# An adaLN attention and expert kernel whose opening stage is rewritten: loads from two queues, waits per load, order tables of its own

**Profile.** One profiled execution on the slowest core, in us unless ns is written; L12 is line 12 of the kernel. 1 busy time (PEld: TensorE's weight loads), 2 busy tenths in 40 slices (PEclk: granted clock), 3 DMA queues, 4 the chain that ended last, 5 costly groups with the idle time before them and its releaser, 6 DMA issues.

```text
span 1039.0 us, 21080 instructions
## 1 busy us (share of the span) xinstructions
PE 996.1 (96%) x5428; PEld 834.6 (80%) x5428; DVE 797.3 (77%) x2042; ACT 666.8 (64%) x1370; POOL 543.3 (52%) x622
## 2 busy tenths in 40 slices
PE   4899999999999999999999999998999999999997
PEld 3788888888888888888888888886777777777775
DVE  4788788688788778888867887886987777777764
ACT  2666666466667556666736766665867767767654
POOL 4554553454454345545444544531866666666654
PEclk9999999999999999999999999999999999999999
DMA  9000000000000000000000000003836536536530
GB/s 296 2 1 0 0 0 1 1 0 0 0 0 0 0 0 0 0 0 0 0 0 1 1 0 0 0 1 78 173 93 145 118 88 145 117 87 144 125 78 11
DMA packets 30375, 44.30 MB, mean 43 GB/s; under 512 B 3169, under 2 KB 12929, under 8 KB 29953
## 3 DMA queue, kind: packets, MB, share of 16 engines
q1 hardware_dynamic: 30336, 43.86, 18.3%
HBM read 41.23 MB, written 2.62 MB: 42 GB/s over the span
## 4 chain that ended last, share of the span: by engine, by line
PE 80%; DVE 9%; issue 4%; ACT 3%; POOL 2%; DMA 2%; SPq 0%; DVEq 0%; POOLq 0%; ACTq 0%
PE mixed L339 23%; PE turned L1242 11%; PE scores L339 10%; PE turned L339 8%; PE scores L1230 7%; PE scores L1232 6%; PE scores L1231 6%; PE project L339 6%; DVE probs L624 3%; DVE pT_hl L643 2%; DVE probs L921 1%; DVE probs L916 1%; ACT L1140 1%; DMA qT_hl<-flat_out 1%; DMA qT<-in_L_attn_Wo_dram 1%
## 5 line engine op out<-in xcount | busy, mean ns | idle before, releaser
L339 PE MATMUL mixed<-pT_hl,v_hl 128*128 128x512 f32 (+3 forms) x1152 | 283.0, 363 | 11.1 <-DVE pT_hl L643 11.1
L1007 ACT ACTIVATE pT_hl<-turned 128x512 fp32r<-128x512 f32 (+3 forms) x384 | 184.0, 489 | 116.9 <-PE turned L1242 105.9
L473 POOL TENSOR_SCALAR probs<-probs,rtotal 128x512 f32<-128x512 f32 (+6 forms) x224 | 165.4, 743 | 156.5 <-DVE rtotal L630 154.7
L558 POOL TENSOR_TENSOR pT_hl<-probs,pT_hl 128x512 fp32r<-128x512 f32 x136 | 175.9, 1294 | 109.1 <-ACT pT_hl L1112 108.7
L643 DVE TENSOR_TENSOR pT_hl<-turned,pT_hl 128x512 fp32r<-128x512 f32 (+3 forms) x384 | 206.6, 552 | 18.6 <-ACT pT_hl L1007 15.4
L339 PEld LDWEIGHTS mixed<-pT_hl,v_hl 128*128 128x128 f32 x1152 | 185.3, 189 | 41.6 <-DVE pT_hl L643 21.3
L999 ACT ACTIVATE probs<-probs,nmax 128x512 f32<-128x512 f32 (+6 forms) x224 | 160.2, 716 | 35.2 <-DVE nmax L624 35.2
L624 DVE CUSTOM_DVE_ANT_0 probs<-scores,fence 128x512 f32<-128x512 f32 (+6 forms) x224 | 152.2, 683 | 38.1 <-PE scores L1232 35.9
L1242 PE MATMUL turned<-eye,probs 128*128 128x128 f32 x1152 | 175.1, 274 | 0.1
L1242 PEld LDWEIGHTS turned<-eye,probs 128*128 128x128 f32 x1152 | 138.6, 140 | 28.1 <-DVE pT_hl L643 3.5
L1230 PE MATMUL scores<-kT_hl,qT_hl 128*128 128x512 f32 (+5 forms) x384 | 138.3, 360 | 2.7 <-DVE nmax L624 1.9
(11 more groups left out here) (146 smaller groups left out, 1384.4 us busy)
## 6 DMA issues: line engine op xcount, KB each, us to landing
qT_hl<-flat_out SPq DMA_DIRECT2D x16, 512.0 KB, 5.9
kT_hl<-flat_out SPq DMA_DIRECT2D x16, 512.0 KB, 7.3
wo_hl<-flat_out SPq DMA_DIRECT2D x16, 512.0 KB, 6.4
arena<-flat_out SPq DMA_DIRECT2D x16, 512.0 KB, 6.6
x<-in_L_attn_x_dram SPq DMA_DIRECT2D x4, 512.0 KB, 7.8
out_dram<-x SPq DMA_DIRECT2D x8, 256.0 KB, 2.3
w<-in_L_ffn_Wg_dram SPq DMA_DIRECT2D x1, 1024.0 KB, 6.7
w<-in_L_ffn_Wu_dram SPq DMA_DIRECT2D x1, 1024.0 KB, 7.1
```

Source lines behind the costliest of these rows:

```text
L339: mm = pe.matmul(to, left[a], right[c], start=first and n == 0, stop=last and n == 2)
L473: pool.tensor_scalar(probs[:, at], probs[:, at], rtotal[:, i:i + 1], 1.0, ALU.mult, ALU.mult)\
L558: pool.tensor_tensor(act_hl[:, LO, z, :], hf[:, r, :], f32(act_hl[:, HI, z, :]), ALU.subtract)\
L1007: act.activation(pT_hl[:, HI, s % RING, at], turned[s % 2][:, at], ACT.Copy).then_inc(p_high, 1)
```

**Timings so far.**

| what | value |
|---|---|
| time, median of 3 runs (lowest to highest) | 1040.6 us (1039.91 to 1041.58) |
| profiled execution: its time, its span | 1040.82 us, 1039.0 us |
| busy in the span: PE, DVE, ACT, POOL | 996.1, 797.3, 666.8, 543.3 us |
| PE busy, share of the span | 96% |
| issue and DMA in the chain that ended last | 4% and 2% |
| granted TensorE clock, mean | 0.997 |
| loaded by one issue: Wg, Wu, Wd of the experts | 1024 KB each |
| loaded by one issue: Wq, pe, Wo, and x of one batch row | 512 KB each |

**Computes.**

```python
mod = (silu(c) @ wmod).reshape(4, 6, 1, -1)
sa, ca, ga, sb, cb, gb = (mod[:, j] for j in range(6))
ga, gb = ((2 * (g >= 0) - 1) * maximum(abs(g), 0.25) for g in (ga, gb))
h = layernorm(x) * (1 + ca) + sa
q = (h @ Wq + bq).reshape(4, 1024, 8, 128) + pe
k, v = split(h @ Wkv + bkv, 2); k = k + pe
x = x + ga * (softmax(causal(q @ k.T / sqrt(128))) @ v).reshape(4, 1024, 1024) @ Wo
h = layernorm(x) * (1 + cb) + sb
x = x + gb * (shared(h) + routed(h))        # 32 experts, 8 chosen, weights Wg, Wu, Wd
```

**Modification.** The opening no longer goes through the lists of `turn_row` but through its own: `PE_START`, `DVE_START`, `ACT_START`. SyncE loads c, x in two halves, wmod, Wq (first head apart), Wo and the other rows of x; ScalarE's queue loads eye, Wkv, pe, the biases and the mask. Most of them have semaphores of their own. The statistics and the inverse deviation are taken by halves. Of the six modulation products the first two have their own bank, signal and copy; the vectors of the gates follow after the normalisation. ScalarE and VectorE split the normalised rows and the first head's queries. Wo is loaded into the space of the expert weight Wd and split last, behind the opening's last maximum, and the expert weights are loaded only behind that split.

```diff
@@ -94,6 +94,16 @@
             ("exp", 0)]
 POOL_TAIL = [("rstd", 0), ("weights", 0), ("x", 0), ("x", 1), ("query", 0), ("query", 1), ("weights", 1), ("norm", 3),
              ("norm", 2), ("norm", 1), ("norm", 0)]
+
+PE_START = [("x", 0), ("x", 1), ("project", 0), ("keys", 0), ("keys", 1), ("project", 1), ("values", 0), ("score", 3),
+            ("score", 2), ("values", 1), ("score", 1), ("score", 0), ("score", 7)]
+DVE_START = [("x", 0), ("x", 1), ("gates", 0), ("x_low", 0), ("x_low", 1), ("query", 0), ("k_sum", 0), ("q_low", 0),
+             ("k_sum", 1), ("k_low", 0), ("query", 1), ("k_low", 1), ("q_low", 1), ("max", 3), ("v_low", 0), ("max", 2),
+             ("inverse", 3), ("v_low", 1), ("inverse", 2), ("max", 1), ("max", 0), ("inverse", 1), ("inverse", 0),
+             ("max", 7), ("wo_low", 0)]
+ACT_START = [("x", 0), ("x_high", 0), ("x", 1), ("x_high", 1), ("q_high", 0), ("k_high", 0), ("k_high", 1),
+             ("q_high", 1), ("v_high", 0), ("exp", 3), ("v_high", 1), ("exp", 2), ("exp", 1), ("exp", 0),
+             ("wo_high", 0)]
 
 OLD_ROW = {"turn", "apply", "wo", "low", "high", "out", "y"}
 RING = 3
@@ -189,7 +199,7 @@
         oT_hl = arena[:, :].rearrange("p (a h t) -> p a h t", a=2, h=HEADS)
         w3_hl = arena[:, 0:6 * UNITS * P].rearrange("p (a m u n) -> p a m u n", a=2, m=3, u=UNITS)
         xn = yT[:, :, :].rearrange("p u (k e) -> p (u k) e", e=P)
-        wo = qT[:, :].rearrange("p (h e) -> p h e", h=HEADS)
+        wo = w3[:, 2, 0:HEADS, :]
         kT = hT
         wmod = probs[:, 0:6 * P]
...
@@ -353,28 +369,30 @@
                 return scores[PLACE[i] % 2][:, score_span(i)]
             return probs[:, PROB_AT[i]:PROB_AT[i + 1]]
 
+        def mod_ps(j):
+
+            return mixed if j <= SCALE_A else project
+
         def is_first(t):
             return isinstance(t, int) and t == 0
 
-        ATTN_IN = 16 * 7
+        ATTN_IN = 16 * 4
         block = ctx.enter_context(nc.Block())
 
         @block.sync
         def _(sp):
             sp.dma_start(cT[:, 0, :], c_in).then_inc(c_loaded, 16)
             xd = x_in.rearrange("b (n p) e -> b p n e", p=P)
-            sp.dma_start(x[:, 0:BLOCKS, :], xd[0]).then_inc(x_first, 16)
+            for u in range(2):
+                sp.dma_start(x[:, 4 * u:4 * u + 4, :], xd[0, :, 4 * u:4 * u + 4, :]).then_inc(x_half[u], 16)
             sp.dma_start(wmod, wmod_in).then_inc(mod_in, 16)
-            sp.dma_start(eye[:], eye_in).then_inc(eye_loaded, 16)
-            sp.dma_start(wkv[:], Wkv).then_inc(attn_in, 16)
-            sp.dma_start(wq[:], Wq.rearrange("e (h d) -> e h d", h=HEADS)).then_inc(attn_in, 16)
-            sp.dma_start(peT[:], pe_in).then_inc(attn_in, 16)
-            sp.dma_start(mask, mask_in).then_inc(attn_in, 16)
-            sp.dma_start(bqT[:], bq).then_inc(attn_in, 16)
-            sp.dma_start(bkvT[:], bkv).then_inc(attn_in, 16)
-            sp.dma_start(wo[:], Wo.rearrange("(h d) e -> d h e", h=HEADS)).then_inc(attn_in, 16)
+            wq_by_head = Wq.rearrange("e (h d) -> e h d", h=HEADS)
+            sp.dma_start(wq[:, 0:1, :], wq_by_head[:, 0:1, :]).then_inc(wq_first, 16)
+            sp.dma_start(wq[:, 1:, :], wq_by_head[:, 1:, :]).then_inc(wq_rest, 16)
+            sp.dma_start(wo, Wo.rearrange("(h d) e -> d h e", h=HEADS)).then_inc(wo_in, 16)
             for b in range(1, BATCH):
                 sp.dma_start(x[:, b * BLOCKS:(b + 1) * BLOCKS, :], xd[b]).then_inc(x_rest, 16)
+            sp.wait_ge(wo_split, 1)
             sp.wait_ge(padded, 1)
             for m, (many, one) in enumerate(((Wg, Wg_s), (Wu, Wu_s))):
                 sp.dma_start(w3[:, m, 0:PAIRS, :], many).then_inc(ffn_in, 16)
@@ -438,16 +456,18 @@
             pool.memset(minus_half[:], -0.5).then_inc(pool_setup, 1)
             pool.sem_inc(q_split, CREDIT)
             pool.sem_inc(act_split, CREDIT)
+            pool.memset(fence[:, 0:TOKENS - P], 0.0)
             pool.wait_ge(pool_setup, 1)
+            pool.wait_ge(first_step, 3)
+            pool.tensor_tensor(rstd[:, 0:4], var_eps[:, 0:4], minus_half[:, 0:4], ALU.pow).then_inc(first_rstd, 1)
             pool.wait_ge(ln_step, 3)
-            pool.tensor_tensor(rstd[:], var_eps[:], minus_half[:], ALU.pow).then_inc(rstd_done, 1)
-            pool.wait_ge(attn_in, ATTN_IN)
-            pool.wait_ge(eye_loaded, 16)
+            pool.tensor_tensor(rstd[:, 4:], var_eps[:, 4:], minus_half[:, 4:], ALU.pow).then_inc(rstd_done, 1)
+            pool.wait_ge(wkv_in, 16)
             pool.tensor_scalar(wkv_hl[:, HI, :], wkv[:], 1.0, 1.0, ALU.mult, ALU.mult).then_inc(pool_setup, 1)
             pool.wait_ge(pool_setup, 2)
             pool.tensor_tensor(wkv_hl[:, LO, :], wkv[:], f32(wkv_hl[:, HI, :]), ALU.subtract).then_inc(pool_setup, 1)
-            pool.memset(fence[:, 0:TOKENS - P], 0.0)
-            pool.tensor_scalar(fence[:, TOKENS - P:], mask, -1.0, 1.0, ALU.mult, ALU.mult).then_inc(pool_setup, 1)
+            pool.wait_ge(attn_in, ATTN_IN)
+            pool.wait_ge(wq_first, 16)
 
             def weights(n, h):
 
@@ -499,8 +519,7 @@
 
                 for what, i in POOL_TAIL:
                     if what == "rstd":
-                        if not is_first(b):
-                            rstd_of(b)
+                        rstd_of(b)
                     elif what == "x":
                         split_x(b, i)
                     elif what == "weights":
@@ -570,7 +589,14 @@
                     if more and p == 9:
                         split_x2(t + 1, (u + 1) % 2)
 
-            prepare(0)
+            weights(0, 0)
+            pool.tensor_scalar(fence[:, TOKENS - P:], mask, -1.0, 1.0, ALU.mult, ALU.mult).then_inc(pool_setup, 1)
+            pool.wait_ge(wq_rest, 16)
+            pool.wait_ge(q_mm, 2)
+            weights(1, 1)
+            for what, i in POOL_TAIL:
+                if what == "norm":
+                    norm(0, i)
             with pool.Fori(0, BATCH - 1) as b:
                 heads(b)
                 prepare(b + 1)
...
-            dve.wait_ge(c_exp, 1)
-            dve.tensor_scalar(cT[:, 2, :], cT[:, 1, :], 1.0, None, ALU.add).then_inc(dve_setup, 1)
-            dve.wait_ge(dve_setup, 1)
-            dve.reciprocal(c_inv[:], cT[:, 2, :]).then_inc(dve_setup, 1)
-            dve.wait_ge(dve_setup, 2)
-            dve.tensor_tensor(cT[:, 3, :], cT[:, 0, :], c_inv[:], ALU.mult).then_inc(dve_setup, 1)
...
-            def mod_vectors():
...
+            def mod_copy(first, last):
+                return dve.tensor_copy(mod[:, :, first:last].rearrange("p b j -> p j b"),
+                                       mod_ps(first)[:, first * BATCH:last * BATCH].rearrange("p (j b) -> p j b", b=BATCH))
+
+            def first_mod():
                 dve.wait_ge(mod_mm, 1)
-                dve.tensor_copy(mod[:].rearrange("p b j -> p j b"),
-                                project[:, 0:6 * BATCH].rearrange("p (j b) -> p j b", j=6)).then_inc(dve_setup, 1)
+                mod_copy(SHIFT_A, SCALE_A + 1).then_inc(dve_setup, 1)
                 dve.wait_ge(dve_setup, 4)
+                dve.tensor_scalar(mod[:, :, SCALE_A], mod[:, :, SCALE_A], 1.0, None, ALU.add).then_inc(dve_setup, 1)
+                dve.wait_ge(dve_setup, 5)
+                ln_mod_of(0)
+
+            def other_mod():
+                dve.wait_ge(mod_mm, 2)
+                mod_copy(GATE_A, GATE_F + 1).then_inc(dve_setup, 1)
+                dve.wait_ge(dve_setup, 6)
 
...
+            def first_statistics(u, step):
+
+                at = slice(4 * u, 4 * u + 4)
+                dve.wait_ge(x_half[u], 16)
+                for k in range(4 * u, 4 * u + 4):
+                    last = dve.bn_stats(stats[:, k, :], x[:, k, :])
+                last.then_inc(step, 1)
+                dve.wait_ge(step, 1)
+                for k in range(4 * u, 4 * u + 4):
+                    last = dve.bn_aggr(mv[:, k, :], stats[:, k, :])
+                last.then_inc(step, 1)
+                dve.wait_ge(step, 2)
+                dve.tensor_scalar(var_eps[:, at], mv[:, at, 1], LN_EPS, None, ALU.add).then_inc(step, 1)
+
+            def first_normalise(u):
+                dve.wait_ge((first_rstd, rstd_done)[u], 1)
+                for k in range(4 * u, 4 * u + 4):
+                    last = dve.tensor_scalar(xn[:, k, :], x[:, k, :], mv[:, k, 0:1], rstd[:, k:k + 1],
+                                             ALU.subtract, ALU.mult)
+                last.then_inc(xn_done, 1)
+
+            def first_x_low(u):
+                at = slice(u * HALF, (u + 1) * HALF)
+                dve.wait_ge(hT_high, u + 1)
+                dve.tensor_tensor(hT_hl[:, LO, at], hT[:, at], f32(hT_hl[:, HI, at]), ALU.subtract).then_inc(hT_split, 1)
+
+            def first_query_low(u):
+                at = slice(u * HALF, (u + 1) * HALF)
+                dve.wait_ge(q_high, u + 1)
+                dve.tensor_tensor(qT_hl[:, LO, at], qT[:, at], f32(qT_hl[:, HI, at]), ALU.subtract).then_inc(q_split, 1)
+
+            def wo_low():
```

(120 more changed lines are left out.)

**Forecast.** TensorE bounds the kernel once the heads run (busy 96%); the opening gains 6.3 us at the first maximum, partly given back on VectorE, leaving about -5.5 us: 1035.1 us predicted, range 1031.5 to 1038.0.

**After the run.** About level: a run takes 0.31% less time than it did.

The changed kernel takes 1037.4 us (median of 7 runs, 1036.40 to 1039.54), the kernel before 1040.39 us (median of 7 runs). The ratio is 0.9969 with a 95% interval of 0.9955 to 0.9983: 3.0 us faster by the medians, where 5.5 us were forecast.

A forecast was written before the change was run, and what follows sets the result against it.

The forecast's parts named there:

- the gain of 6.3 us at the first row maximum: Opening: first row maximum some 6.3 us earlier, from the first half of rows split 5 us earlier and queries 1.3 us.
- The main cause: First 33 us: the chain waits for Wo at 12.62 us, then runs serially through GpSimd; the change removes this from the path.
- the earlier first split: First half of normalised rows, waiting only for x, wmod and the second modulation matmul: split at about 12.9 us, 5 us earlier.
- the split of the queries by two engines: First queries split on ScalarE and VectorE instead of GpSimd: estimated at 1.3 us more gain before the first row maximum.
- modulation vectors at 8.6 us: Opening: short modulation vectors ready at about 8.6 us, the start of the sum for the first row split.
- the competition of the second queue with x and wmod: Loads: the second queue competes for the DMA engines; the forecast counted this within the 8.6 us.
- the forecast's terms: Vectors to first split: half normalisation 1.07 us, half transposes 1.03, modulate 0.72, about 0.7 each for two split halves, plus handovers.
- The price on VectorE: VectorE, opening: part of the gain given back, leaving 4.4 us if none is absorbed in the first head, up to 6.7.
- The low part of Wo: VectorE: 1.27 us that formerly filled a wait, now right before the maximum that started at 33.87 us.
- The value splits: VectorE: now standing between the opening's maxima, costing about 0.7 us.
- The gain lasts: After the opening TensorE takes over, so the gain stays until the end: about -5.5 us.
- The way in which the forecast saw it end slower: First heads: late expert weights and their 3 MB of writes disturb, VectorE's longer list eats the rest: about 1043 us; slower 0.03.

**Why the forecast named the direction, the mechanism and nearly twice the size.**

The forecast said: TensorE mostly waits in the first 33 us (it was busy for 17.1 of them before); after the change the first rows no longer wait for the last attention load and GpSimd's serial work; the gain of 6.3 us at the first row maximum shrinks to 5.5 us and lasts to the end. Measured were 3.0 us (1040.39 to 1037.40 us, ratio 0.9969, interval 0.9955 to 0.9983).

**The main cause was right.** The kernel became faster because GpSimd's work behind the landing of Wo (12.62 us) no longer stands between the loads and the first matmuls on the split rows. The end of that first split moved from 17.94 to 15.38 us, and the first head's apply of 256 columns (probabilities times values on TensorE) from 39.59 to 37.09 us. With loads, waits and splits all put back as they were and the new order tables kept, that apply came at 39.57 us and the ratio was 0.9988: the gain was gone but for 0.12%. In that kernel Wo landed 1.41 us later than before the change, so the order tables and the mask tile that is cleared early make up for about as much; what they are worth in the full change was not measured by itself.

**The two parts don't add up.** The forecast credited the earlier first split (early loads, and two engines that split) with 5 us and the split of the queries by two engines with another 1.3 us. With the splits put back on GpSimd and the new loads kept the kernel took 1037.26 us, the same as the full change; with the loads put back and the new splits kept, 1038.3 us. Either one alone takes most of GpSimd's serial work off the path: with early loads GpSimd has done its preparation before the rows arrive, and with the splits elsewhere its preparation runs beside them. For the splits alone the trace shows it (that apply at 37.84 us, and at 39.57 with both undone), while the intervals of the two times overlap.

**The 5.0 us at the first maximum were in part luck.** The first split ended 2.6 us earlier, not 5. Behind it, up to the first maximum, 7.62 us passed instead of 10.06, a gain of 2.4 us where the forecast had 1.3 for the queries. That was not the work of the two engines: with GpSimd splitting rows and queries it took 6.68 us (16.10 to 22.78), and with loads and splits both put back and only the new order kept 8.02 us (18.47 to 26.49). The 1.3 us were wrong as a term.

**The term that was mis-sized most: modulation vectors at 8.6 us.** They were ready at 10.79 us, later than before (10.40). The forecast named the competition of the second queue with x and wmod and took it too lightly: the products, which need wmod, started at 9.14 us instead of 6.05. In the four profiled kernels that kept the position table on the second queue the modulation products started at 8.75 to 9.42 us, in the three with one queue (the kernel before among them) at 6.05 to 7.01 us. The Trainium skill, page "DMA: Bandwidth & Descriptors", section "Issuing engines are not separate DMA queues", says that loads from different issuing engines "will ultimately run on the same 16 DMA engines and interleave with each other". This trace agrees: wmod took 6.9 us from issue to landing beside the table's 512 KB, 5.4 us with only the identity matrix and Wkv on the second queue, and 4.3 us before the change, with one queue. From the vectors to the end of the first split it took 4.59 us, where the forecast's terms add up to 4.2 us and leave 0.1 for all handovers.

With table, biases and mask issued behind wmod the kernel took 1035.4 us, 2.0 us less than the full change; with TensorE kept busy by extra matmuls the same move took the ratio from 0.9962 to 0.9933. The traces show less of it. In the first pair 0.87 us were won at the first projection and 0.37 us at the first maximum, and in between the second projection took 1.48 us instead of 0.91; in the second pair 0.84 us were won at the first maximum and 0.85 us at the apply. But a trace is one execution. In the second pair it was the fastest of five on the one side (1036.04 us, median 1036.99) and the slowest of five on the other (1035.38 us, median 1033.91), so this pair of traces can't be held against the 0.29%. Where the other executions won the rest is in no trace.

**What the forecast did not have: TensorE's clock.** In the profiled execution the granted clock fell from 2.4 to 1.2 GHz (0.51 granted from 26.3 to 29.8 us) after a stretch of short waits, and the three passes of the last scores slowed down. From the start of those scores to the apply took 10.74 us (26.35 to 37.09); in the kernel with GpSimd's splits, whose clock stayed up, it took 9.46 us (26.41 to 35.87). That is 1.28 us of what was won and then lost between the first maximum (5.0 us won) and the apply (2.5 us). Of the six profiled kernels with the new order and without extra matmuls, the changed one among them, three show the fall before the first head and three don't, so it is not a fixed cost of the change. Keeping TensorE busy took it away there and brought the apply to 34.94 us, but the time moved by less than the measurement can tell (0.9962 against 0.9969).

**The price on VectorE was put in the right place and somewhat too small.** Of 6.3 us at the first maximum the forecast passed 5.5 on, so 0.8 us were to be given back: a middle between nothing and the 2.0 us of its two terms (6.3 less these is 4.3, not the 4.4 it names). In the five traces without a fall at the last scores 1.2 to 1.5 us were given back (with the splits on GpSimd 5.22 us at the first maximum and 3.72 at the apply). The low part of Wo took 1.22 us where the forecast put it. The value splits, counted with 0.7 us, are two of 0.69 us each, and both now stand between the maxima. With the split of Wo moved off VectorE the maximum behind it closed up by 1.43 us, and from the start of the last scores to the apply 9.97 us passed instead of 10.74, both at the fallen clock: 0.77 of the 1.22 us reach the apply. The time can't resolve that (0.9965 against 0.9969).

**The gain lasts, as forecast.** In all seven edited kernels what is won at the apply is found again near the end, at the seventh of the eight output writes, within 0.4 us (3.86 and 4.22 us with the table behind wmod, 3.72 and 3.57 us with the splits on GpSimd). The profiled execution of the full change is the exception, with 2.50 and 1.27 us; it lost the difference where the experts begin, with 0.66 of the clock granted from 720 to 730 us against 0.89 before.

**The way in which the forecast saw it end slower did not come.** The expert weights, held back until Wo is split, loaded at 336 GB/s in the stretch from 33 to 37 us beside the first head, and the first full head behind it lasted 19.37 us from one apply of 256 columns to the next (37.09 to 56.46), against 19.15 us before (39.59 to 58.74). In two edited kernels that load these weights just as late, the one with the table behind wmod and the one with the splits on GpSimd, it lasted 19.16 and 19.15 us; with Wo split early, when these weights had landed before 33 us, it lasted 19.39 us. So the late weights don't disturb it.

So of the 2.5 us that were missing, the late wmod explains most by the times of two pairs of runs (2.0 us, and 0.29%); the intervals of the first pair just overlap (0.9934 to 0.9960 and 0.9955 to 0.9983), those of the second don't meet. The 1.28 us of the clock are those of one trace, of the slowest execution (mean granted clock 0.995). The next slowest has 0.994 and 1038.71 us, the other five 0.996 to 0.998 and 1036.40 to 1037.76 us. How many of them lost time to the clock in the opening is not on record, so the 1.28 us can't be charged to the median, and the runs don't divide the sum exactly.

**What to carry to other kernels.**

When loads move to a second queue, add up the bytes that will be in flight beside the load that is needed first; here the second queue took bandwidth from the first (wmod landed 6.9 us after its issue, and 5.4 us with the table moved behind it), and a large table that is needed late belongs behind the small matrix that is needed early. When a change removes the same wait in two ways, don't add the two gains: ask what is left on the path if only one of them is done. A price on an engine that waits again in the next stage may reach the end only in part (0.77 of 1.22 us here), so follow it at least to the next point at which the bounding engine waits. And when a change is worth 0.3%, one trace is one draw: look where its execution lies among the others before its microseconds are charged to the median.

**What the runs showed of the hardware.**

- The clock fell after a stretch (23.0 to 26.3 us) in which TensorE was busy for 2.11 of 3.30 us in the changed kernel and for 2.30 in the one with Wo split off VectorE. It didn't fall after the same stretch with 2.12 us in the kernel with the table behind wmod and 2.23 us in the one with the splits on GpSimd. In the kernel that was kept busy it fell once, for 11.6 to 15.0 us (0.52 granted), after a stretch from 8.2 to 11.6 us in which TensorE was busy for 2.17 of 3.40 us. The busy time of these stretches doesn't tell when it falls.
- At the start the profile's granted clock can't be taken at its word: for 15.0 to 21.0 us of the changed kernel it gives 1.00 throughout, but the three passes of the first projection took 1.65 us at 15.43 us and those of the second 0.91 us at 19.44 us. The first record of the granted clock in that trace lies at 19.5 us, at 20.7 us with the table behind wmod (second projection at 18.57 us: 1.48 us) and at 4.9 us in the kernel kept busy (first projection: 1.05 us); ahead of it the 1.00 stands for no record. The Trainium skill, page "TensorE: Matmul & The Clock Gate", section "What's actually happening", says that "the default state is throttled, and activity releases the throttle"; these durations agree with that, and the granted clock of the opening does not show it.
- VectorE's wait for the first half of x, issued at 1.21 us, ended between 4.55 and 5.30 us in the four profiled kernels that load eye, Wkv and the position table from ScalarE's queue, and at 5.06 and 5.95 us in the two that load only eye and Wkv from it: the first 256 KB of this kernel carry up to 0.9 us of spread with the order of loads unchanged, as much as some of the terms that were disputed here.
